# Four graph layers on one core: the two graph steps of the first layer as one block in Horner form, with the tile order listed per engine

### Which function is being tuned?

```python
def _adj_from_feats(Xa, W1, W2, W3):
    logits = (Xa @ W1) @ W2 @ (Xa @ W3).T
    # per row: softmax, keep the largest entries until their sum reaches 0.9, softmax of those kept
    ...
S = S + eye(n); R = S / S.sum(axis=1, keepdims=True)
Xf, Xa, Z = X, X, 0
for s in range(2):
    A = _adj_from_feats(Xa, W1, W2, W3)
    Xf = R @ Xf
    Xa = A @ Xa
    Z = Z + (Xf @ U1s[s] + Xa @ U2s[s])
Y = X + Z          # then a layer norm with gamma and beta
```

### What was edited?

`norm_phase` and the two calls of `graph_step` are replaced by one `graph_phase`. The sum is taken in Horner form: B0 = X U1_0 and B1 = X U1_1 are formed once; C = B0 + R B1; Y = X + R C + A0 X U2_0 + A1 E with E = (A0 X) U2_1. B0, C, E and partial sums go through DRAM. W1 W2 is formed once, so one 128-wide matmul gives both k and q. Scores use rows 0 to 63 and 64 to 127 of TensorE in turn. In each step VectorE bisects eleven tiles in batches of four, four, two and one, and ScalarE five tiles in two interleaved lanes (tiles 0, 6, 12 and tiles 5, 11); ScalarE does the two passes, and GpSimd does the one-column arithmetic between the passes as a chain of four dependent operations. GpSimd also does the 128 x 512 sums. The work of every engine follows a listed order. The count of ones of `adj` moves to the attention phase.

```diff
-            first_sem = norm_phase(nc, io, XA[0], QK[0], (w1, w2, w3), ident, inv_degree, ones_seen, has_ones, tiled)
-            for s in range(2):
-                last_sem = graph_step(nc, io, s, XA, QK, (w1, w2, w3), ident, inv_degree, y_dram, xf_dram, tiled)
+        used_sems = graph_phase(nc, io, ident, (y1_dram, y2_dram, b0_dram, c_dram, e_dram, q_dram, k_dram), y_dram, tiled)
...
+ORDER = {
+    "PE": """
+scores:0.0 scores:0.1 scores:0.2 scores:0.3 scores:0.4 scores:0.5 B:0.0 B:1.0 B:0.1 B:1.1 B:0.2 B:1.2 B:0.3 B:1.3 B:0.4
...
+    "ACT": """
...
+Be:1.15 R:0.5 S:0.5 R:0.0 S:0.0 R:0.5 S:0.5 R:0.0 S:0.0 rele:0.0 R:0.5 S:0.5 exp:0.6 R:0.0 S:0.0 R:0.5 S:0.5 R:0.0 rele:0.1
...
+BATCHES = [[1, 2, 3, 4], [7, 8, 9, 10], [13, 14], [15]]
+ACT_LANES = [[0, 6, 12], [5, 11]]
...
+        def _(pool):
...
+                elif what == "chain":
+                    u, k = lane[s, i], steps.get((s, i), 0)
...
+                    pool.wait_ge(passed, pass_turn[s, i, k] + 1)
+                    chain(nc.gpsimd.tensor_scalar(lack[:, u:u + 1], balance[:, u:u + 1], float(N), at, ALU.add, ALU.mult))
+                    chain(nc.gpsimd.tensor_scalar(lack[:, u:u + 1], lack[:, u:u + 1], goal_2[:, u:u + 1], 0.5, ALU.add, ALU.mult))
+                    chain(nc.gpsimd.tensor_scalar(lack[:, u:u + 1], lack[:, u:u + 1], excess[:, u:u + 1], reached_by - missed_by,
+                                                  ALU.is_le, ALU.mult))
+                    if k + 1 < BISECT_STEPS:
+                        nc.gpsimd.tensor_scalar(at, lack[:, u:u + 1], missed_by, at, ALU.add, ALU.mult).then_inc(trial_set, 1)
...
+                elif what == "rnd":
+                    tiles, k = BATCHES[i], steps.get((s, i), 0)
...
+                    chain(nc.vector.tensor_scalar(trial[:, 0:w], floor[:, 0:w], up[k], None, ALU.mult))
+                    for m, tile in enumerate(tiles):
+                        row = prob[:, slot_of[s, tile], :]
+                        chain(nc.vector.scalar_tensor_tensor(out=junk[:, :], in0=row, scalar=trial[:, m:m + 1], in1=row,
+                                                             op0=ALU.is_ge, op1=ALU.mult, accum_out=mass[:, m:m + 1]))
+                    chain(nc.vector.tensor_tensor(met[:, 0:w], mass[:, 0:w], goal[:, 0:w], ALU.is_ge))
+                    chain(nc.vector.copy_predicated(floor[:, 0:w], met[:, 0:w], trial[:, 0:w]))
...
+                elif what in ("R", "S"):
+                    u, k = lane[s, i], steps.get((what, s, i), 0)
...
+                    act.wait_ge(trial_set, trial_turn[s, i, k] + 1)
...
+                    nc.scalar.activation(junk_act[:, m % 2, :], prob[:, slot_of[s, i], :], ACT.Relu if what == "R" else ACT.Sign,
+                                         bias=neg_trial[:, u:u + 1],
+                                         accum_out=(excess if what == "R" else balance)[:, u:u + 1]).then_inc(passed, 1)
...
+                    for c in range(CH):
+                        half = slice((c % 2) * A, (c % 2 + 1) * A)
+                        mm = nc.tensor.matmul(L(i)[:, c * 512:(c + 1) * 512], q_tile[half, n % 2, :], KK[half, c * 512:(c + 1) * 512],
+                                              start=True, stop=True)
...
@@ def attention_phase
+                    nc.vector.tensor_scalar(void[:, :], adj_rows[:, i % 2, :], 1.0, 0.0, ALU.is_equal, ALU.add,
+                                            accum_out=ones_seen[:, i:i + 1]).then_inc(ones_counted, 1)
+                    dve.wait_ge(ones_counted, i + 1)
```

More of the change, by code:

```diff
@@ new lines @@
+chain:1.11 chain:1.12 addo:1.4 addf:1.12 chain:1.12 chain:1.11 chain:1.12 addf:1.15 chain:1.11 chain:1.12 chain:1.11
+chain:1.12 addo:1.5 chain:1.11 chain:1.12 chain:1.11 addo:1.6 chain:1.12 chain:1.12 chain:1.12 chain:1.12 chain:1.12
+addo:1.7 chain:1.12 chain:1.12 chain:1.12 addo:1.8 chain:1.12 chain:1.12 chain:1.12 addo:1.9 chain:1.12 addo:1.10 addo:1.11
+addo:1.13 addo:1.14 addo:1.12 addo:1.15
+""",
+    "SP": """
+q:0.0 q:0.1 row:0.0 row:0.1 adj:0.0.0 adj:0.0.1 adj:0.0.2 row:0.2 q:0.2 row:0.3 q:0.3 row:0.4 q:0.4 row:0.5 q:0.5 q:0.6
@@ L139, in norm_phase, with listed, graph_phase @@
+ACT_LANES = [[0, 6, 12], [5, 11]]
+def listed(engine):
+    for item in ORDER[engine].split():
+        what, numbers = item.split(":")
+        yield (what, *(int(n) for n in numbers.split(".")))
+def graph_phase(nc, io, ident, dram, y_dram, tiled):
     N, D = io["x"].shape
+    A = io["l0_w1"].shape[1]
     NT, KT, T = N // P, D // P, 4
[L141 to L164 removed]
@@ L170, in _ @@
                 sp.dma_start(xin[:, g * T:(g + 1) * T, :], tiled(io["x"])[:, g * T:(g + 1) * T, :]).then_inc(x_in[g], 16)
[L171 to L178, removed]
+                if g == 0:
+                    sp.dma_start(w1t, io["l0_w1t"]).then_inc(w_in, 16)
+                    sp.dma_start(w2, io["l0_w2"]).then_inc(w_in, 16)
+                    sp.dma_start(w31[:, :, 0:A], io["l0_w3"].rearrange("(k p) a -> p k a", p=P)).then_inc(w_in, 16)
@@ L180, in _ @@
+            for b in range(2):
+                sp.wait_ge(c_out[b], 16 * max(n for item, n in c_stored.items() if c_turn[item] % 2 == b))
+                sp.wait_ge(y_out[b], 16 * (len(y_turn) // 2))
         @block.gpsimd
         def _(pool):
+            chain = Chain(pool, pool_chain)
             make_identity(nc, pool, ident, id_made)
-            pool.wait_ge(ones_added, 1)
-            nc.gpsimd.partition_all_reduce(ones_all[:], ones_seen[:, NT:NT + 1], P,
-                                           bass.bass_isa.ReduceOp.add).then_inc(ones_spread, 1)
+            steps = {}
@@ new lines, in _ @@
+            for what, s, i, *rest in listed("POOL"):
+                n = s * NT + i
+                if what == "init":
+                    u = lane[s, i]
+                    pool.wait_ge(exp_done, n + 1)
+                    chain(nc.gpsimd.tensor_scalar(goal_2[:, u:u + 1], total[:, n:n + 1], 2 * TOP_P, None, ALU.mult))
+                    nc.gpsimd.tensor_scalar(neg_trial[:, u:u + 1], total[:, n:n + 1], -LEAST * up[0], None, ALU.mult).then_inc(trial_set, 1)
+                elif what == "chain":
+                    u, k = lane[s, i], steps.get((s, i), 0)
+                    steps[s, i] = k + 1
+                    reached_by = up[k + 1] if k + 1 < BISECT_STEPS else 1.0 - 2e-6
+                    missed_by = reached_by / up[k]
+                    at = neg_trial[:, u:u + 1]
+                    pool.wait_ge(passed, pass_turn[s, i, k] + 1)
[5 more added lines that the diff above has]
+                        nc.gpsimd.tensor_scalar(at, lack[:, u:u + 1], missed_by, at, ALU.add, ALU.mult).then_inc(trial_set, 1)
+                    else:
+                        chain(nc.gpsimd.tensor_scalar(at, lack[:, u:u + 1], missed_by, at, ALU.add, ALU.mult))
+                        nc.gpsimd.tensor_scalar(lane_floor[:, n:n + 1], at, -1.0, None, ALU.mult).then_inc(floor_set, 1)
+                elif what == "addy":
+                    row = y_row[:, y_turn["uye", 0, i] % 2, :]
+                    pool.wait_ge(s_emptied, s_turn["uy", 0, i] + 1)
+                    nc.gpsimd.tensor_tensor(row, row, X[:, i, :], ALU.add).then_inc(y_added, 1)
+                else:
+                    m = adds[s, i, what]
+                    pool.wait_ge(in_loaded[m % 2], 16 * (m // 2 + 1))
+                    if what == "addo":
+                        row = y_row[:, y_turn["xa", 1, i] % 2, :]
+                        pool.wait_ge(s_emptied, s_turn["mm", 1, i] + 1)
+                    else:
+                        row = c_row[:, c_turn["rele", s, i] % 2, :]
+                        pool.wait_ge(s_emptied, s_turn["rel", s, i] + 1)
+                    sum_to = row
+                    if what == "addc" and i >= STRAIGHT:
+                        pool.wait_ge(y_added, NT)
+                        pool.wait_ge(a_filled, NT)
+                        sum_to = C[:, i, :]
+                    nc.gpsimd.tensor_tensor(sum_to, row, row_in[:, m % 2, :], ALU.add).then_inc(row_added, 1)
@@ new lines, in _ @@
+            for what, s, i in listed("DVE"):
+                if what == "max":
+                    n = s * NT + i
+                    dve.wait_ge(scores_done, 2 * (n + 1))
+                    nc.vector.tensor_reduce(neg_max[:, n:n + 1], L(i), AX.X, ALU.max, negate=True).then_inc(max_done, 1)
+                elif what == "rnd":
+                    tiles, k = BATCHES[i], steps.get((s, i), 0)
+                    steps[s, i] = k + 1
+                    w = len(tiles)
+                    if k == 0:
+                        first = s * NT + tiles[0]
+                        dve.wait_ge(exp_done, first + w)
+                        chain(nc.vector.tensor_scalar(goal[:, 0:w], total[:, first:first + w], TOP_P, None, ALU.mult))
+                        chain(nc.vector.tensor_scalar(floor[:, 0:w], total[:, first:first + w], LEAST, None, ALU.mult))
+                    chain(nc.vector.tensor_scalar(trial[:, 0:w], floor[:, 0:w], up[k], None, ALU.mult))
```

(185 more changed lines are left out.)

893 lines of the change are left out of this document (452 added, 441 removed).

### What does the profiler show before the change?

One profiled execution on the slowest core, in us unless ns is written; L12 is line 12 of the kernel. 1 busy time (PEld: TensorE's weight loads), 2 busy tenths in 40 slices (PEclk: granted clock), 3 DMA queues, 4 the chain that ended last, 5 costly groups with the idle time before them and its releaser, 6 DMA issues. The chain is left out here.

```text
span 3124.3 us, 24386 instructions
## 1 busy us (share of the span) xinstructions
PE 2712.7 (87%) x8064; PEld 1168.3 (37%) x8064; DVE 2196.4 (70%) x2910; ACT 1500.9 (48%) x2375; POOL 26.7 (1%) x40
## 2 busy tenths in 40 slices
PE   5498799988779888998988786999999985799999
PEld 2143344444334333444433342444444442222224
DVE  5499899899980799898999835512223337789892
ACT  2588687778661677787876721211111111402202
POOL 0000000000000000000000000000000000000000
PEclk9598899999899888999988897999999997899999
DMA  3321110110001211110100005112232225110212
GB/s 152 153 66 51 36 32 29 33 32 16 7 7 46 92 45 33 35 33 29 41 19 14 21 10 161 54 40 69 80 121 94 81 83 207 55 38 32 62 34 75
DMA packets 123059, 181.11 MB, mean 58 GB/s; under 512 B 10776, under 2 KB 77208, under 8 KB 117432
## 3 DMA queue, kind: packets, MB, share of 16 engines
q1 hardware_dynamic: 122944, 179.62, 17.4%
HBM read 145.84 MB, written 33.75 MB: 57 GB/s over the span
## 5 line engine op out<-in xcount | busy, mean ns | idle before, releaser
L442 DVE SCALAR_TENSOR_TENSOR g_junk<-g_prob,g_trial 128x2048 uint8<-128x2048 f32 x504 | 1172.2, 2351 | 11.9
L658 PE MATMUL g_psum<-feat,g_PT 128*128 128x512 f32 x1024 | 487.7, 627 | 59.6 <-ACT g_PT L493 59.5
L634 PE MATMUL g_psum<-feat,g_adj_T 128*128 128x512 f32 x1024 | 451.7, 599 | 0.0
L515 ACT ACTIVATE g_junk_act<-g_prob,g_neg_trial 128x2048 uint8<-128x2048 f32 x168 | 336.6, 2004 | 5.4
L514 ACT ACTIVATE g_junk_act<-g_prob,g_neg_trial 128x2048 uint8<-128x2048 f32 x168 | 337.0, 2006 | 2.5
L1601 DVE SCALAR_TENSOR_TENSOR e_prob<-e_source,reach,edge 128x2048 f32<-128x2048 f32 (+1 forms) x160 | 298.6, 1921 | 42.4 <-PE e_acc L1632 14.6
L658 PEld LDWEIGHTS g_psum<-feat,g_PT 128*128 128x128 f32 x1024 | 197.7, 201 | 285.1 <-issue 216.5
L634 PEld LDWEIGHTS g_psum<-feat,g_adj_T 128*128 128x128 f32 x1024 | 198.1, 193 | 252.6 <-issue 244.2
L1632 PE MATMUL e_acc<-e_prob,Wh 128*64 128x512 f32 x1024 | 231.7, 602 | 18.0 <-ACT Wh L1521 17.0
L997 PE MATMUL t_psO<-V,t_PT 128*128 128x512 f32 x512 | 229.3, 596 | 4.7 <-ACT t_PT L946 4.7
L982 PE MATMUL t_psL<-kT,qT 128*128 128x512 f32 x512 | 224.2, 596 | 3.4 <-DVE t_score L908 2.4
(11 more groups left out here) (181 smaller groups left out, 2691.5 us busy)
## 6 DMA issues: line engine op xcount, KB each, us to landing
g_adj_T<-in_adj_t_dram SPq DMA_DIRECT2D x256, 128.0 KB, 2.4
a_adj_rows<-in_adj_dram SPq DMA_DIRECT2D x16, 1024.0 KB, 8.5
t_adj_rows<-in_adj_dram SPq DMA_DIRECT2D x16, 1024.0 KB, 8.1
t_adj_T<-in_adj_t_dram SPq DMA_DIRECT2D x16, 1024.0 KB, 6.0
y_scratch<-g_y_row SPq DMA_DIRECT2D x32, 256.0 KB, 2.0
e_source<-src SPq DMA_DIRECT2D x8, 1024.0 KB, 6.4
a_xin<-in_x_dram SPq DMA_DIRECT2D x4, 1024.0 KB, 9.1
g_u<-in_l_u_dram SPq DMA_DIRECT2D x4, 1024.0 KB, 11.8
```

Source lines behind the costliest of these rows:

```text
L442: link(nc.vector.scalar_tensor_tensor(out=junk[:, t % 2, :], in0=prob[:, slot, :], scalar=trial[:, t:t + 1], in1=prob[:, slot, :], op0=ALU ...
L515: chain(nc.scalar.activation(junk_act[:, :], p, ACT.Sign, bias=neg_trial[:, :], accum_out=balance[:, :]))
L634: mm = nc.tensor.matmul(ps[:, :], adj_T[:, n % RING, jj, :], Xf[:, j, :], start=False, stop=(j == NT - 1))
L658: mm = nc.tensor.matmul(ps[:, :], PT[:, nPT % 2, n * P:(n + 1) * P], Xa[:, j, :], start=(j == 0), stop=(j == NT - 1))
```

### How long did it take before?

| | us |
|---|---|
| median of 3 runs (lowest to highest) | 3126.23 (3124.27 to 3126.32) |
| profiled execution, its own time | 3126.06 |
| its span | 3124.3 |
| TensorE busy | 2712.7 (87%) |
| VectorE busy | 2196.4 (70%) |
| ScalarE busy | 1500.9 (48%) |
| GpSimd busy | 26.7 (1%) |

### What was predicted before the run?

VectorE set the pace before; the GpSimd chain was taken to decide the changed bisection. Gains of 50 (bisection), 50 (start), 50 (joint) and 30 (tail) less 5 us took 175 off 3126, giving 2951; predicted 2950 us, between 2840 and 3070.

### Faster or slower?

Run time went up by 1.2%.

The changed kernel takes 3163.44 us in the median of 4 runs (3154.24 to 3168.89), the kernel before 3125.48 us in the median of 4. The ratio is 1.0119, 95% interval 1.0095 to 1.0143: 1.2% slower. The profiled execution of the changed kernel took 3154.24 us with a span of 3152.3 us, 28 us more than the span before.

The account below looks back on a forecast made before the run.

Parts of the forecast that it names:

- Start: Before the first bisection: counting ones and loading all adj rows no longer stand ahead, so it begins 50 us sooner.
- Joint between the two graph steps: Gap between the graph steps: shrinks from 102 to about 50 us, since single tiles end last and their keys are ready sooner.
- Last tail: After the last graph step's bisection: the tail loses some 30 us.
- Count of ones in the attention phase: Attention phase: the moved count should hide under TensorE, at a cost of 5 us.
- VectorE's own work in a bisection stretch: Graph steps: 49 us of passes and 20 to 40 us of small operations leave VectorE, so 730 falls to 690 to 700 us.
- The held-back chains: GpSimd arithmetic between ScalarE passes: most of four chained operations wait for a VectorE pass each, six to nine us a chain.
- lane step: ScalarE bisection lanes: a step takes 11 to 13 us; lane 0 has 63, and GpSimd serves both lanes in order.
- The step that failed: Bisection of each graph step: 760 us, 788 before, so 25 us gained in each of two steps.
- a way to the slower side: Bisection: locked chains starve ScalarE, listed order makes VectorE wait for late lane tiles; 870 us a step, about 3165 us; slower 0.12.

### Why was the prediction wrong?

The prediction was 2950 us, between 2840 and 3070; measured were 3163 us. The main cause of the outcome is that the dependent GpSimd operations are held back by VectorE's bisection passes, and that this delay goes round through ScalarE and TensorE and comes back to VectorE as late scores. With VectorE passes that read one operand from SBUF instead of two, as many and nearly as long (2.35 us after 2.40), the kernel took 2815 us instead of 3163.

- Start: forecast 50 us sooner to the first bisection, by taking the count of ones of `adj` and the row loads from ahead of it. Measured 152.0 to 100.6 us, 51 us. The size was right; no run separates the two reasons.
- Joint between the two graph steps: forecast 102 to about 50 us. Measured 63 us, so 13 us less gain.
- Last tail, from the last mask to the first projection of the next layer: forecast 30 us less. Measured 86 to 55 us, 31 us. The size was right.
- Count of ones in the attention phase: forecast a loss of 5 us. The whole rest of the kernel takes 1215 us after 1216, so it costs nothing: VectorE's wait for TensorE's scores there fell from 231 to 194 us.
- VectorE's own work in a bisection stretch: forecast 690 to 700 us a step, from 730. Measured 667 and 669 us. The forecast does not follow from its own terms: 49 us of passes and 20 to 40 us of small operations taken from 730 leave 641 to 661 us. The passes were longer, 2.40 us after 2.35, which is 11 us in 231 of them.
- The held-back chains: forecast, from one GpSimd copy of 2.25 us inside a VectorE pass of 2.35 us, that most of the four operations of a chain wait for a pass each, six to nine us a chain, and that a lane step (two ScalarE passes and the chain after them) takes 11 to 13 us. That GpSimd is held back was right. The size of the chain was not: a chain took 4.2 us on average, and a third of the operations (266 of 830) took 2 us or more. Most began while VectorE was between passes or waiting. The lane step came out as forecast, 11.8 and 12.0 us on average in the 63 steps of lane 0, and that is luck. With VectorE passes that read one operand a chain took 1.5 us, and such a step still took 9.2 and 9.1 us. Two passes with their readings are 4.1 us of that (445.05 to 449.13 us in the changed kernel), so some 3.5 us are neither passes nor chain; the forecast had no term for them.
- The step that failed is the sum of a bisection stretch: "I take 760 us for the bisection of a step". It was 841 and 878 us, 199 us off in both together, which is nearly all of the miss of 212 us. 63 lane steps of about 12 us make 756 us, and VectorE's 695 us were set beside them, as if two engines ran next to each other and only the longer counted. Lane 0 did take 741 and 756 us. But VectorE stood still for 174 and 209 us of the stretches, 106 and 172 us of that for scores, and still had 113 and 141 us to go when lane 0 had ended. The two are not independent. The evictions for TensorE stand in ScalarE's listed order behind the passes of the lanes. ScalarE waited 432 us for chains, TensorE waited 99 us for the copies of transposed tiles alone, and VectorE waited for scores. With the passes reading one operand these waits are 74 us for the chain, 18 us for the copies, 10 and 17 us for the scores, and the stretches 685 and 694 us.

The prediction named a way to the slower side, with its price: held-back chains that starve ScalarE, a listed order that makes VectorE wait for late lane tiles, 870 us a step, 3165 us. That is close to what happened, but the 2 us between 3165 and 3163 are luck: the stretches averaged 859 us, the joint was 13 us off the other way, and VectorE waited 33 and 16 us for the thresholds of lane tiles and far longer for scores. Slower had a chance of 0.12 and same 0.03, and 1.2% slower lies between these two. The held copy had been seen, and the change puts 420 dependent operations of that kind into each step beside 231 VectorE passes, which was a reason to give the slower side more.

Three runs say where the cost sits. With one GpSimd operation a step instead of four, still held back (1.13 us on average), the kernel took 2843 us: one held operation is covered by the other lane (ScalarE waited 45 us for it), four in a row are not (432 us). With the arithmetic put back on ScalarE, 348 us more work for it, the kernel took 3091 us, less than before the change (ratio 0.9891). So the other parts of the change gain 33 us with the arithmetic on ScalarE. The kernels with the short chain or with one-operand passes, which compute other thresholds, are 281 and 309 us under the kernel before (2843 and 2815 against 3124 us); the chain of four held-back operations is what stands between them and 3163 us, but for 24 us of shorter passes in the one-operand kernel. With half of the R products left out of TensorE the kernel took 3172 us, but TensorE's waits grew by as much as its work fell (184 and 177 us), so that run does not settle what TensorE's own work costs. That the listed order with the same matmuls does not make the scores late by itself is shown by the kernel with one-operand passes.

The Trainium skill bears on this in "SBUF — State Buffer", section "SBUF: two separate sides": GpSimd and VectorE share a port pair, and a VectorE operation with two SBUF inputs and a GpSimd operation that reads SBUF exclude each other, so that the one that starts first keeps the pair for its whole length. The traces agree: a one-column GpSimd operation took 2.29 us inside a two-operand pass of 2.35 us and 0.27 us inside a one-operand pass.

What stays open: how much of the wait for scores a listed order with the true lengths of the chains would take back, as no order but this one was run, and how much of the gain of the one-operand kernel came by TensorE's clock (0.98 and 0.93 in its bisection stretches, 0.91 and 0.86 in the changed kernel).

### What carries over to other kernels?

Before arithmetic goes to GpSimd, look in the trace at what one of its small operations costs while VectorE does the work that it will do then; for a chain of dependent operations count up to one VectorE pass for each (here a third of them took 2 us or more, and the average was 0.96 us, after 0.30 us beside one-operand passes), and shorten the chain or let VectorE's passes read a single SBUF operand. Where several engines follow fixed orders with waits on each other, the length of a stretch is not the longest engine's work: a late engine stops the others through every eviction that stands behind its wait. Here the stretches were 841 and 878 us with no engine busy for more than 680. If the price on the other side rests on a row that has been measured, give it more than a small chance.

### What did the runs show of the hardware that was not expected?

The holding back works in both directions. A VectorE bisection pass that met a GpSimd sum of 128 x 512 elements took 3.28 us instead of 2.35 us, here in the changed kernel. There 22 of the 462 passes took more than 2.6 us; in the kernel with one-operand passes none did. The sum on GpSimd first, then the pass:

```profile
444.98 1.27 POOL L566 TENSOR_TENSOR g_late_room<-g_late_room,g_X 128x512 f32<-128x512 f32 x1
```

```profile
445.12 3.28 DVE L609 SCALAR_TENSOR_TENSOR g_junk<-g_prob,g_trial 128x2048 uint8<-128x2048 f32 x1
```

A VectorE pass with one operand and a column of thresholds took 2.35 us on average, as long as the two-operand pass alone, where the count against a constant had taken 2.29 us; so the one-operand form gains next to nothing by its own length; what it gains is that GpSimd is not held back beside it (0.27 us for a one-column operation instead of 2.29 us).
